# Two-layer transformer kernel: a hand-drawn SBUF map, layer seam and feed-forward entry written out in their own orders, per-tile norms on ScalarE

### Which function is being tuned?

```
x: 4 x 256 tokens of 512, float32            # layernorm without weights
x = x + LN(attn0(LN(x)))     # 32 heads of 16, one k/v head, ALiBi, causal, out @ Wo
x = x + LN(ffn0(LN(x)))      # x @ W.T + bias + 16 gated rank-16 adapters (merged into W)
x = x + LN(attn1(LN(x)))     # 32 q heads and 8 k/v heads of 128, RoPE, causal, out @ Wo.T
x = x + LN(swiglu(LN(x)))    # silu(x @ Wg.T) * (x @ Wu.T) @ Wd.T, F = 1376
```

### Which lines change?

All of SBUF from a fixed offset on is divided into regions by hand, so that layer 1's first weights and tables are loaded while layer 0 still runs, and XT is held as two halves. Hooks (`ahead`) let layer 0's steps of the third and fourth sequence, and the steps behind them, carry layer 1's entry: weight loads and splits, the norms and turning of tiles 0 to 3, the first unit's k/v and half of its q projection. The first and the last unit, which were the general step with parts switched off, and the feed-forward opening are written out. The batched norm (`BatchNorm`, two tiles at a time, applied by VectorE) is replaced by `TileNorm` with `apply_act` on ScalarE; the tail's sums move to GpSimd. The first three units' output is copied into `acc` instead of added to zeros. The two innermost loops keep their products.

```diff
-        l0 = layer0(nc, dram, bounce, sb, X, ps, consts)
+        ahead = {}
+        regions = memory(nc, LOW)
+        l0 = layer0(nc, dram, bounce, sb, regions, ahead, X, ps, consts)
...
 class Stream:
-    def post_apply(self, dve, rnd, b):
-        self.post.apply(dve, rnd * NB + b, self.rows(self.acc, b), self.rows(self.acc, b))
+    def post_apply(self, act, rnd, n):
+        self.post.apply_act(act, rnd * NT + n, self.acc[:, n, :], self.acc[:, n, :])
+    def pre_apply(self, act, rnd, n):
+        if rnd * NT + n >= 2 * BT:
+            act.wait_ge(self.turned, rnd * NT + n - 2 * BT + 1)
+        self.pre.apply_act(act, rnd * NT + n, self.X[:, n, :], self.tok[:, n % (2 * BT), :])
...
+    def tensor_ahead(pe, b, s):
+        if b == NB - 1 and s in (5, 9):
+            n = (s - 5) // 4
+            pe.wait_ge(l0["ffn_out"], BT + n + 1)
+            stream.turn(pe, 0, n, 6 + n)
+        if b == NB and s in (2, 3):
+            pe.wait_ge(l0["masked"], 2 * l0["heads"])
+            stream.turn(pe, 0, s, BS[s - 2])
+        if b == NB and s == 8:
+            pe.wait_ge(stream.lo_out, BT + 1)
+            pe.wait_ge(kvw_lo, 1)
+            project_kv(pe, 0, 0)
+        if b == NB and s == 10:
+            pe.wait_ge(qw_lo, 1)
+            project_q(pe, 0, 0, 0)
 
-    def tensor(pe):
+    def tensor(pe, ffn_opening):
+        pe.wait_ge(stream.lo_out, 2 * BT)
+        turn_v(pe, 0, 0)
+        pe.wait_ge(qw_lo, 2)
+        project_q(pe, 0, 0, 1)
         tail["pe_wo"](pe)
-        for t in range(2 * BT):
-            stream.turn(pe, 0, t, FIRST_BANKS[t])
-        pe.wait_ge(stream.lo_out, BT)
-        pe.wait_ge(kvw_lo, 1)
-        project_kv(pe, 0, 0)
-        tail["pe_x1T"](pe)
-        for t in range(2 * BT, NT - BT):
-            stream.turn(pe, 0, t, FIRST_BANKS[t])
-        pe.wait_ge(qw_lo, 2)
-        pe.wait_ge(stream.lo_out, 2 * BT)
-        project_q(pe, 0, 0, 0)
-        project_q(pe, 0, 0, 1)
-        tail["pe_ffn"](pe)
-        turn_v(pe, 0, 0)
-        pe.wait_ge(stream.lo_out, NT - BT)
+        def first():
+            for h in range(HG):
+                scores(pe, 0, 0, h)
+            pe.wait_ge(l0["oT_out"], 2 * NB * KD)
+            project_kv(pe, 1, 1)
+            pe.wait_ge(l0["o_sum"], l0["pairs"])
+            stream.turn(pe, 0, 2 * BT, BO)
+            pe.wait_ge(l0["wo_out"], NT - 1)
+            stream.turn(pe, 0, 2 * BT + 1, BM[1])
+            project_q(pe, 1, 1, 0)
+            turn_prob(pe, 0, 0, 0)
+            turn_prob(pe, 0, 0, 1)
+            project_q(pe, 1, 1, 1)
+            tail["pe_x1T"](pe)
+            turn_v(pe, 1, 1)
+            turn_prob(pe, 0, 0, 2)
+            turn_prob(pe, 0, 0, 3)
+            prob_v(pe, 0, 0, 0)
+            tail["pe_ffn"](pe)
...
+        def last():
+            u, b = U - 1, NB - 1
+            prob_v(pe, u - 1, b - 1, 1)
+            for h in range(HG):
+                scores(pe, u, b, h)
+            for t in range(BT):
+                project_out(pe, u - 1, b - 1, t)
+            for h in range(HG):
+                turn_prob(pe, u, b, h)
+            for p in range(2):
+                prob_v(pe, u, b, p)
+            stream.turn(pe, 1, BT, BM[0])
+            stream.turn(pe, 1, BT + 1, BP[0])
+            pe.wait_ge(added, U * 2 - 2)
+            for t in range(BT):
+                project_out(pe, u, b, t)
...
+    def tensor_opening(pe):
+        pe.wait_ge(stream.lo_out, NT + NT // C)
+        gate_up(pe, 0, 0, 0)
+        for t in range(NT // C, NT // C + BT):
+            stream.turn(pe, 1, t, banks[t - NT // C])
+        gate_up(pe, 1, 1, 0)
+        for t in range(NT // C + BT, NT):
+            stream.turn(pe, 1, t, banks[t - NT // C])
+        pe.wait_ge(stream.lo_out, 2 * NT)
+        for f in range(2):
+            gate_up(pe, f, f, 1)
+        down(pe, (0,), 0, 0)
...
     def add(f):
-                if isinstance(f, int) and f == FT - 2 and t % BT == BT - 1:
+                if isinstance(f, int) and f == FT - 2:
                     dve.wait_ge(down_added, f * NT + t + 1)
-                    b = t // BT
-                    stream.post_moments(dve, 1, b)
-                    if b:
-                        stream.post_apply(dve, 1, b - 1)
+                    stream.post_moments(dve, 1, t)
             if isinstance(f, int) and f == FT - 2:
-                stream.post_apply(dve, 1, NB - 1)
-                stream.add(dve, 1, NB - 1)
+                for t in range(LAST_SUMS, NT):
+                    stream.add(dve, 1, t)
```

More of the change, by code:

```diff
@@ L48 @@
 SW = P + 2 * P
+LOW = 4 * 1024
+LAST_SUMS = NT - 3
 def alibi_slopes(n):
@@ L108, in constants, with __init__, __call__, again @@
     }
+class Region:
+    def __init__(self, nc, start, size):
+        self.nc, self.start, self.next, self.end = nc, start, start, start + size
+    def __call__(self, name, shape, dt):
+        tensor = self.nc.alloc_sbuf_tensor_at(name, shape, dt, offset=self.next)
+        size = int(np.prod(shape[1:])) * mybir.dt.size(dt)
+        self.next += (size + 31) // 32 * 32
+        assert self.next <= self.end, (name, self.next - self.end)
+        return tensor
+    def again(self):
+        return Region(self.nc, self.start, self.end - self.start)
+    def part(self, size):
+        self.next += size
+        return Region(self.nc, self.next - size, size)
 def stand_apart(engine):
@@ L251, in layer0 @@
     vT = sb("vT0", [HD0, TB], F32)
+    bias_raw = sb("bias_raw", [2, D], F32)
+    bias_hi = sb("bias_hi", [2, D], F32R)
     v = sb("v0", [P, BT, HD0], F32)
     v_rest = sb("v_rest0", [P, 2, BT, HD0], F32)
+    gate_w = sb("gate_w", [P, 2, ER], F32)
+    gate_p = sb("gate_p", [P, ER], F32)
+    pair_rows = sb("pair_rows", [2, P + 1], F32)
+    sb = regions["steps"].again()
+    q_aug = sb("q_aug", [KX, H0, TB], BF16)
+    k_aug = [sb(f"k_aug{n}", [KX, TB], BF16) for n in range(2)]
     v_aug = [sb(f"v_aug{n}", [P, BT, 64], BF16) for n in range(2)]
@@ L1142, in pe_beside @@
             pe_q(pe, b + 1, 3)
+        if b == NB and s == 6:
+            last_wo(pe, 0, 0)
+        ahead["tensor"](pe, b, s)
     last = NB - 1
@@ L1153, in inverse, with stats, moments, last_wo @@
     def inverse(norm):
[L1154 to L1159, removed]
+        return lambda pl, t: norm.inverse(pl, last * BT + t, minus_half)
+    def stats(start, norm):
+        def moments(dve, t):
+            start(dve, last, t)
+            norm.moments(dve, last * BT + t)
+        return moments
+    def last_wo(pe, t, half):
+        if half == 0:
+            pe.wait_ge(ffn_out, (last - 1) * BT + t + 1)
+        pe_wo(pe, last, t, half)
+    def rest_wo(pe):
+        last_wo(pe, 0, 1)
+        last_wo(pe, 1, 0)
+        last_wo(pe, 1, 1)
     def last_x1T(pe, t):
         pe.wait_ge(wo_out, last * BT + t + 1)
+        pe.wait_ge(ahead["lo_out"], last * BT)
         pe_x1T(pe, last, t)
@@ new lines, in layer1_attention @@
+    sb = regions["first"]
+    k_sum, k_rot, vT = (sb(name, [P, TB], F32) for name in ("k_sum1", "k_rot1", "vT1"))
+    k = [pair(sb, "k1_0", [P, TB]), k_odd]
+    sb = regions["queries"]
+    q_sum, q_rot = sb("q_sum1", [P, 2, TB], F32), sb("q_rot1", [P, 2, TB], F32)
+    q_even = pair(sb, "q1_0", [P, HG, TB])
+    v = [pair(sb, f"v1_{n}", [P, BT, HD1]) for n in range(2)]
+    sb = regions["after"]
+    q_odd_hi = sb("q1_1_hi", [P, HG, TB], F32R)
+    wo = (sb("wo1_hi", [P, HG, D], F32R), wo_lo_part)
@@ L1442, in scores @@
             pe.wait_ge(q_lo, u * 2 + h // 2 + 1)
+        if h == 1 and isinstance(u, int) and u == 1:
+            pe.wait_ge(q_lo, u * 2 + 2)
+        if h == 1 and isinstance(u, int) and u == 0:
+            pe.wait_ge(v_lo, 1)
         if (h >= 2 or past(u, 1)):
@@ new lines, in second, with both @@
+    def second(g, b):
+        return isinstance(g, int) and g == 0 and b == 1
+    def both(step):
+        for t in range(BT):
+            step(t)
+    def tensor_ahead(pe, b, s):
[13 more added lines that the diff above has]
+            project_q(pe, 0, 0, 0)
@@ L1647, in scalar, with first, step @@
         act_q(act, 0, 0, 0)
+        act_v_hi(act, 0, 0)
         act_q_hi(act, 0, 0, 0)
         act_q(act, 0, 0, 1)
+        stream.pre_apply(act, 0, 2 * BT)
+        tail["act_wo_out"](act, 0)
         act_q_hi(act, 0, 0, 1)
-        tail["act_ffn_out"](act)
-        act_v_hi(act, 0, 0)
-        act.wait_ge(*tail["ffn_over"])
-        act_wo(act, 0)
-        def step(g, b, before, after):
+        stream.pre_apply(act, 0, 2 * BT + 1)
+        tail["act_wo_out"](act, 1)
+        def first():
+            act_exp(act, 0, 0, 0)
+            act_exp(act, 0, 0, 1)
+            both(lambda t: tail["act_a2"](act, t))
+            act_exp(act, 0, 0, 2)
+            act_exp(act, 0, 0, 3)
+            stream.hi(act, 0, 2 * BT, BO)
+            stream.hi(act, 0, 2 * BT + 1, BM[1])
+            act_kv(act, 1, 1)
+            act_k_hi(act, 1, 1)
+            act_q(act, 1, 1, 0)
+            act_pT(act, 0, 0, 0)
+            act_pT(act, 0, 0, 1)
```

(232 more changed lines are left out.)

748 lines of the change are left out of this document (354 added, 394 removed).

### Where does the old version spend its time?

How to read it: one execution, slowest core, us unless ns; L and a number is a source line. 1 busy time by engine, 2 the same in 40 slices (tenths; PEclk the granted TensorE clock), 3 DMA queues, 4 the chain that set the end, 5 groups by cost and what they waited for, 6 DMA issues and landing times.

```text
span 1188.7 us, 22841 instructions
## 1 busy us (share of the span) xinstructions
PE 1075.5 (90%) x7400; PEld 934.9 (79%) x7400; DVE 737.5 (62%) x2271; ACT 617.4 (52%) x1463; POOL 623.3 (52%) x720
## 2 busy tenths in 40 slices
PE   4678897886799999999999999999999978999995
PEld 3366675655789999999999999999999856888884
DVE  3778787748676666565666666565665765433446
ACT  3477677743557565656666675666566531111110
POOL 1488888863536355544544463554446224544444
PEclk9698899987999999999999999999999988999998
DMA  7211202012001011001001110110000100111101
GB/s 256 61 58 36 75 25 71 17 61 96 34 4 54 1 37 54 31 4 53 35 0 53 35 53 0 35 53 13 23 0 2 53 1 29 52 54 53 53 1 71
DMA packets 36920, 50.38 MB, mean 42 GB/s; under 512 B 4835, under 2 KB 26225, under 8 KB 35827
## 3 DMA queue, kind: packets, MB, share of 16 engines
q1 hardware_dynamic: 36240, 49.27, 12.3%
q10 hardware_dynamic: 614, 0.29, 0.1%
HBM read 44.10 MB, written 5.24 MB: 42 GB/s over the span
## 4 chain that ended last, share of the span: by engine, by line
PE 66%; DVE 7%; ACT 2%; issue 2%; POOL 2%; DVEq 0%; ACTq 0%; POOLq 0%
PE bank L177 21%; PE bank L178 21%; PE bank L179 21%; PE bank L1455 3%; DVE turn_tok L1243 1%; DVE q_sum L1725 1%; DVE post_six L1225 1%; ACT prob L1624 1%; DVE XT_lo L1313 1%; POOL prob L1901 1%; PE bank L1434 1%; DVE pre_six L1225 1%; DVE acc L1243 0%; POOL q_rot L1893 0%; DVE ln_six L133 0%
## 5 line engine op out<-in xcount | busy, mean ns | idle before, releaser
L177 PE MATMUL bank<-XT_hi,w_hi 128*128 128x256 f32 x768 | 221.3, 288 | 9.2 <-DVE v_lo L1734 5.4
L179 PE MATMUL bank<-XT_hi,w_lo 128*128 128x256 f32 x768 | 217.9, 284 | 0.0
L178 PE MATMUL bank<-XT_lo,w_hi 128*128 128x256 f32 x768 | 217.7, 284 | 0.0
L177 PEld LDWEIGHTS bank<-XT_hi,w_hi 128*128 128x128 f32 x768 | 146.7, 191 | 9.8 <-DVE v_lo L1734 5.6
L1624 ACT ACTIVATE prob<-prob,neg_max 128x128 f32<-128x128 f32 (+1 forms) x256 | 113.4, 445 | 67.6 <-DVE neg_max L1744 67.6
L178 PEld LDWEIGHTS bank<-XT_lo,w_hi 128*128 128x128 f32 x768 | 146.5, 191 | 0.0
L179 PEld LDWEIGHTS bank<-XT_hi,w_lo 128*128 128x128 f32 x768 | 146.4, 191 | 0.0
L1901 POOL TENSOR_SCALAR prob<-prob,row_inv 128x128 f32<-128x128 f32 (+1 forms) x256 | 138.8, 560 | 4.2 <-DVE row_inv L1752 4.2
L1893 POOL TENSOR_TENSOR q_rot<-q_rot,sin 128x512 f32<-128x512 f32 x64 | 82.7, 1292 | 88.1 <-ACT q_rot L1591 88.1
L425 POOL TENSOR_TENSOR prob_lo<-prob,prob_hi 128x768 f16<-128x768 f32 x64 | 105.1, 1646 | 15.2 <-ACT prob_hi L576 15.2
L177 PE MATMUL bank<-wo_hi,oT_hi 128*128 128x512 f32 x256 | 107.5, 420 | 5.5 <-DVE oT_lo L1760 3.3
(11 more groups left out here) (195 smaller groups left out, 3196.0 us busy)
## 6 DMA issues: line engine op xcount, KB each, us to landing
wo_raw<-in_wo_dram SPq DMA_DIRECT2D x9, 1024.0 KB, 4.8
ffn_raw<-in_ffn_w_dram SPq DMA_DIRECT2D x11, 768.0 KB, 4.3
w_raw<-in_w_dram SPq DMA_DIRECT2D x8, 1024.0 KB, 6.0
q_aug<-q_bounce SPq DMA_DIRECT2D x112, 64.0 KB, 2.2
w_raw<-in_w_dram SPq DMA_DIRECT2D x8, 512.0 KB, 4.1
q_bounce<-q_stage SPq DMA_DIRECT2D x16, 192.0 KB, 1.9
X<-in_x_dram SPq DMA_DIRECT2D x4, 512.0 KB, 9.2
out_dram<-X SPq DMA_DIRECT2D x8, 256.0 KB, 2.0
```

The source lines that it names most:

```text
L177: pe.matmul(out, lh, rh, start=first, stop=False)
L178: pe.matmul(out, lh, rl, start=False, stop=False)
L179: return pe.matmul(out, ll, rh, start=False, stop=last)
```

### How long did it take before?

| | us |
|---|---|
| time, median of 3 | 1187.85 |
| the profiled execution's own time | 1190.48 |
| its span | 1188.7 |
| PE busy | 1075.5 (90%) |
| DVE busy | 737.5 (62%) |
| ACT busy | 617.4 (52%) |
| POOL busy | 623.3 (52%) |

### What did the forecast say?

TensorE was taken as the bound, busy almost throughout the middle, so gains come only where it starves: 22 - 4 + 10 + 6 = 34 us, making 1187.85 about 1154 us, range 1136 to 1174.

### Faster or slower?

Change in run time: -0.44%.

The changed kernel took 1180.49 us (median of 20 runs, 1173.34 to 1186.14), the kernel before 1185.7 us (median of 20, 1181.26 to 1189.68). The ratio is 0.9956, with a 95% interval of 0.9941 to 0.9970: 5.2 us faster, where 34 us were forecast, and outside the range of 1136 to 1174 us. The profiled execution after took 1182.04 us with a span of 1180.2 us. The one before lay 4.8 us above its kernel's median and the one after 1.5 us above, so the 8.5 us between the two traces are some 3 us more than the change is worth over many executions; differences between stretches of the two traces carry that as well.

A forecast was written before the change was run, and what follows sets the result against it.

The forecast's parts named there:

- The seam: Between the layers: first unit projected inside layer 0's last steps, second fills tail waits, VectorE relieved; 22 us back.
- the whole loss of 41 us: Between 220 and 360 us: TensorE idle for 29.4 us, plus another 12 for a clock of 0.89.
- The end: Behind the last product: norm chain per tile and on ScalarE, 4 to 5 us instead of some 11; 6 us back.
- The entry to the feed-forward layer: Between 940 and 1000 us: two tiles' first halves cover last norms, older products fill last softmax; 10 of 21 us back.
- The charge for layer 0: Layer 0's steps: early splits and norms load engines that feed them, GpSimd already nearly full; 4 us lost.

The follow-up runs named there:

- four moves together: Changed kernel with weight split later, norm applies behind the output's high part, last sums to VectorE, and first masks ahead of the tail's moments: 1169.82 us, ratio 0.9866.
- the six edited kernels: Changed kernel with split later, applies later, last sums on VectorE, masks first, these four together, or wait filled with products: 1169.82 to 1180.36 us.

### Why was the prediction wrong?

The direction was right, the size was not: 34 us were forecast and 5.2 measured. The main cause of the outcome, by one trace of each kernel: the change took 8.4 us of TensorE's idle time out of the seam between the layers (from layer 0's last step to the fourth unit of layer 1) and 4.7 us out of the stretch from the last two attention units to the feed-forward layer, and paid 2.8 us in layer 0's last sixteen steps and 2.1 us at the end. These traces lie 8.5 us apart, the medians 5.2. The other 29 us that were forecast did not come, for three reasons.

**The seam (22 us forecast, 8.4 measured) is the step that failed most.** The prediction took the whole loss of 41 us there, idle time and low clock, as one thing of which half comes back when waits are filled.
- The clock didn't come back at all. TensorE was busy for 109.1 us before and after, at a mean granted clock of 0.89 and 0.88 (1.00 is the level of 2.4 GHz), so about 30 us of the seam stood at the level of 1.2 GHz ((1 - 0.89) * 2 * 137.0 = 30 and (1 - 0.88) * 2 * 128.6 = 31), with 27.9 us of idle time and with 19.5 alike. Part of this followed a new wait: behind TensorE's wait of 4.9 us in layer 0's drain the clock stood at 0.51 for 7.5 us, and with products that nobody reads put into that wait it was 0.77 there, in one trace. The Trainium skill, "TensorE: Matmul & The Clock Gate", section "What's actually happening", has the gate set by how busy the engine has been recently; this pair of windows agrees. The kernel gained nothing measurable by those products (1179.40 us), and 13.5 us at the low level ahead of that wait were the same with them; their cause stays open.
- The waits were only partly removed. The old ones of 7.7 and 5.4 us went, but new ones of 4.9, 3.7, 3.3 and 2.6 us stood in the trace. Two of them came in part from the new order on VectorE's list: a weight split of 2.65 us for two pieces, and the statistics of the last sequence's second norm, stood ahead of what TensorE needed next. With the second split moved back the idle time fell by 1.7 us of 19.5. With the first masks ahead of those statistics the wait for the masks' result fell from 3.7 to 2.0 us, while the next wait, for that norm's output, went from 3.3 to 3.5 only. With four moves together, two of them in the seam, 15.8 us of idle time and a clock of 0.88 were left. What holds these 15.8 us was not tested: it may be the serial chain of the last sequence's norms and products, or further placements.

**The end (6 us off forecast, 2.1 us more measured) had the wrong engine, and its old chain was counted too long.** The forecast followed the applies from VectorE to ScalarE and took VectorE's chain for the end's. Per tile, GpSimd's factors are two instructions (0.55 and 0.27 us), where a pair of tiles had one of 0.93 us, and it kept sums of 1.27 us: 2.1 us per tile against VectorE's 1.75. From the fifth tile on GpSimd was the last, and its two closing sums ended 10 us behind the last product. With six of the eight sums on VectorE instead of three, the end fell from 14.7 to 10.7 us and the kernel to 1176.43 us. Even so that is only 1.9 us less than the 12.6 us before. The forecast set 4 to 5 us against "some 11", counted from an accumulation at 1174.77 us, before the last product had ended; the last tile's own stood at 1178.61, from where its chain took 7.0 us, and on ScalarE and VectorE it took 5.8.

**The entry to the feed-forward layer (10 us forecast, 4.7 measured) was halved by a placement.** Behind the last unit's first mask, where two half tiles of products and older products now fill the waits, 9.3 us were gained: 4.7 of idle time and 4.6 of busy time, at a clock of 0.90 instead of 0.86. No run takes these products out again, so that they brought the gain is argued from the order and not shown. Ahead of that mask 4.6 us were lost: ScalarE's two norm applies, which wait for GpSimd, stood ahead of the attention output's high part, which VectorE's low part and the masks follow. With the two applies behind it, 2.4 us of that came back at once, 3.6 us with what followed, and the kernel took 1176.57 us. So 8.3 of the 10 us can be had; the other 2.2 of the 4.6 us were not traced.

**The charge for layer 0 (4 us) was about right**: 2.8 us, in its last sixteen steps. In the traces of the six edited kernels, whose instructions there are the same, these steps took 48.0 to 49.9 us, which is 2.5 to 4.4 us more than before.

The moves for these places, four in one kernel, took 1169.82 us, a ratio of 0.9866 (0.9842 to 0.9891) to the kernel before, an interval clear of the changed kernel's 0.9941 to 0.9970. (The intervals of the two single moves that gave most, at the end and at the last unit, still overlap it; there the stretches of the trace carry the reading.) So 10.7 of the 29 us missing were placements in in-order lists. The rest is some 18 us. By the traces most of it, 10.7 us, lies in the seam, as idle time and low clock that no move here touched; 4.1 us were forecast too much at the end and 1.7 us at the entry to the feed-forward layer.

### What carries over to other kernels?

When an engine's list takes work from another stage, look on that list for the next instruction that the bottleneck engine waits for: 1.6 us of norm applies ahead of it cost 2.4 us here, while the whole rearrangement of the seam brought 8.4 in the trace. When a job moves from one engine to another, sum up the time per tile of every engine that stays in the chain (here GpSimd, at 2.1 us against 1.75), not only of the two between which it moved. And don't book low clock together with idle time as one loss: forecast a return for each, and compare kernels between the same instructions with busy and idle time apart, or a better clock in one execution passes for the effect of an edit.

### What did the runs show of the hardware?

- Sums of two SBUF tensors on GpSimd and VectorE can slow each other. With no such sum on the other engine, GpSimd took 1.27 us and VectorE 0.69 us for 128x512; the sum that GpSimd began at 1169.72 us took 1.81 us, beside two of VectorE's, the first of 0.68 us, which was not slowed, and the second of 1.43 us. The Trainium skill, "GPSIMD Engine Reference", section "Specifications", says that GpSimd's SBUF interfaces are shared with VectorE and contended by its instructions with two SBUF inputs; the 1.81 and 1.43 us agree, the 0.68 us does not show it.
- How long the half clock lasted behind one and the same wait went with the wait's length: 10.2 us in three of four profiles with the full wait and 6.8 us in the fourth, 6.8 us in both profiles in which the weight split stood later (a wait of 2.4 us), 3.4 us in the one with the wait filled. A kernel's executions differ by more than this is worth: the changed kernel's twenty lay between 1173.34 us at a mean clock of 0.970 and 1186.14 us at 0.958.
